# Finishing the output by token groups, and norm scales and offsets in ACT's copies

## The chip, the core and the metric

The kernel runs on one core of a Trainium2 chip. The metric is the device time of one execution in microseconds, the median of several runs. Lines (L1816) and times in us from the first instruction are those of the profile of the kernel before.

## What is computed

Two blocks run one after the other on x of 8 x 512 x 128 (batch, token, channel), each of the form `x = x + s(norm(x)) * silu(g(norm(x)))`. In the first, s is a scan over the tokens and g a local attention with a gated network; the change leaves that alone. In the second block both halves begin with norms that have a scale and an offset:

```python
# s: the attention-like half, n is the norm of xn with scale ln_g and offset ln_b
n  = _ln(x, ln_g, ln_b)
W1 = _mlp(n, h1_w1, h1_b1, h1_w2, h1_b2)
W2 = _mlp(n, h2_w1, h2_b1, h2_w2, h2_b2)
...
out = x + _mlp(_ln(x1, ln_g, ln_b), fm_w1, fm_b1, fm_w2, fm_b2)
# g: attention over the 8 batch rows of a token, then 8 experts with top-2 gates
hn  = layernorm(x, ln1_w, ln1_b)
qkv = hn @ in_proj_w.T + in_proj_b
...
hn2    = layernorm(x1, ln2_w, ln2_b).reshape(s * b, h)
logits = hn2 @ router_w.T
hmid   = gelu(einsum('th,ehf->tef', hn2, w1))
y      = einsum('tef,efh->th', hmid * gates[:, :, None], w2)
return x1 + y
```

## The kernel before, in words

The program is written engine by engine: each of TensorE (PE), VectorE (DVE), ScalarE (ACT), GpSimd (POOL) and SyncE (SP) has its own list of instructions in the order of the code, with semaphores between them (a wait stands on the instruction's own engine and holds up all that is behind it there). There is no scheduler. `meet` lets all engines wait for one another. Everything is float32; a matmul shows as two records.

The second block begins at about 971 us. Its **head** does batch 0 without overlap: POOL multiplies the first block's output by its gate (`gate_y`, L831), PE turns it (`turn_sg`, L2177), DVE adds it to x (`block_out`, L1603), takes statistics (L1585, L1589), POOL forms the reciprocal root (L824, L826), DVE norms (`x1_normed` and `z_normed`, L1597), PE turns the norm z (`turn_z`, L2203) into bank 0, ACT copies it to `zT` (`copy_z`, L1169), and PE projects it to q, k, v (`project_z`, L2211). The scales of the norms are folded into the weights there (`add_biases`, L1563 to L1566, and `add_expert_biases`, L1570 to L1573, on DVE: `w_up`, `inpT`, `m_up` and `routT` are multiplied by the scale), and the offsets into biases, by products of weights with the offset (PE L2185, L2187, L2192, L2193; DVE widens two offsets for them, L1556 and L1557).

Then come eight turns over the batches (`l1_turn`, the middle ones in a hardware loop): up products (L2198) with Gelu on ACT (L1165), two projections, a 512 x 512 product masked to a triangle, two further norms, and the next batch's head.

The **expert stage** takes the tokens in eight groups of 4 batch rows x 128 tokens (m = 0 to 3, h = 0 to 1; g = 2m + h, the middle four in a hardware loop over m). In `group`, PE goes through e = 0 to 9: for expert e two up products (L2326) into one of four banks, and for expert e - 2 the down products (L2335); ACT takes Gelu (L1249); DVE adds the gated result to `e_acc` in `rot_raw` (L1816). Between them the next group is prepared: POOL stages its attention (L859, L863), PE turns and projects it (L2240, L2246), DVE adds and takes statistics (L1695 to L1702), POOL forms the root (`e_rstd_of`, L867, L869), DVE norms (`e_normed`, L1709), PE turns the norm (L2252), ACT copies it (`copy_e_z`, L1197), PE routes (L2258), DVE makes gates (L1714 to L1741). Attention over the batch rows for the group after that runs on POOL (products, L846, L853) and DVE (sums, L1655, L1677), with its exponentials on ACT (L1185, L1189; Exp and Gelu lie in different tables, so each change costs a table load). POOL's last work for a group is to copy its `e_acc` into the k part of `qkv` (`store`, L874).

The **final stage** stands behind `meet` 5: per block m of tokens, all eight batch rows, ACT takes Silu of what was stored, DVE multiplies by `s_out` and adds `x1`, and SP writes 512 KB:

```python
for m in range(MT):                                   # ACT, L1272
    v = qkv[:, m, :, P:2 * P]
    act.activation(v, v, ACT.Silu).then_inc(z_silu_done.sem, 1)
```

Of the kernel before, what the change touches and what calls it, by code (L numbers as in the profile page):

```python
# [75 lines left out]
def build(nc, I, out):  # L76
    with ExitStack() as ctx:
# [236 lines left out]
        fin = cut(2, NB, P)  # L314
        fo = cut(2, NB, P)
# [26 lines left out]
        def wait_alone(eng, semaphore, value):  # L342
# [87 lines left out]
        projections_turned, projections_copied, norm_bias_widened, bias_products_done = (  # L430
            sem(n) for n in ("projections_turned", "projections_copied", "norm_bias_widened", "bias_products"))
# [3 lines left out]
        gate_silu_done, biases_added = sem("gate_silu_done"), sem("biases_added")  # L435
# [129 lines left out]
        def _(sp):  # L565
# [81 lines left out]
        def _(pool):  # L647
# [304 lines left out]
        def _(act):  # L952
# [208 lines left out]
            def gelu_up(b, n, k, j):  # L1161
# [3 lines left out]
                act.activation(hid[:, k % 2, j], bank[4 + n % 2][:, :], ACT.Gelu, bias=up_bias[:, k * KT + j:k * KT + j + 1]).then_inc(mlp_gelu_done.sem, 1)  # L1165
# [1233 lines left out]
```

## Time and profile before

| what | value |
|---|---|
| median of 3 runs | 1533.51 us (1530.33 to 1534.64) |
| the profiled execution | 1538.04 us, its span 1536.3 us |
| busy: PE, DVE, POOL, ACT | 1443.0, 1234.6, 968.0, 887.2 us |
| mean granted clock of TensorE | 0.978 of full speed |

The span is the time from the first to the last instruction. An engine's busy time counts its instructions alone. The chain that ended last is followed back from the last instruction to what released each one. In a timeline, "[1.22 <-DVE scratch L1709]" at a row's end means that the engine was idle for 1.22 us ahead of it and that this instruction ended the wait. PEclk is the clock granted to TensorE, 1.00 for 2.4 GHz and 0.50 for 1.2 GHz.

### The profile page before, as it was taken

The numbers are of one execution on the slowest core, as the hardware profiler recorded it, in microseconds if no ns is written. First come the engines' busy times: TensorE is split into PE (matmuls) and PEld (weight loads), VectorE is DVE, ScalarE is ACT, GpSimd is POOL, SyncE is SP. The second block draws the span as 40 slices with busy tenths as digits, with TensorE's granted clock in tenths as the row PEclk, the third lists the DMA queues.
The fourth block names the chain that finished last, engine by engine and source line by source line (L and its number), as shares of the span: only waits on it lengthen the run. The fifth ranks groups of instructions, "written<-read, shape, count | busy, mean of one in ns | idle before, by whom it ended". The sixth has DMA issues, their size and how long they took to land.

```text
span 1536.3 us, 31775 instructions
## 1 busy us (share of the span) xinstructions
PE 1443.0 (94%) x10076; PEld 900.5 (59%) x10076; DVE 1234.6 (80%) x2719; ACT 887.2 (58%) x2111; POOL 968.0 (63%) x1020
## 2 busy tenths in 40 slices
PE   4699999999989999999999989899999998999995
PEld 2366666666644466666666644545555566777764
DVE  5699999999976699999999976556666688887964
ACT  3677877877842578778778732233333443444442
POOL 5699999999931699999999921333244445434410
PEclk9899999999999999999999999699999999999997
DMA  5001101001120011101111160000000000000001
GB/s 150 14 19 32 31 20 31 20 21 31 25 73 0 19 26 26 31 20 31 24 24 24 26 170 0 1 1 1 0 0 0 1 1 1 1 1 0 0 1 55
DMA packets 35676, 36.52 MB, mean 24 GB/s; under 512 B 6207, under 2 KB 25750, under 8 KB 35606
## 3 DMA queue, kind: packets, MB, share of 16 engines
q1 hardware_dynamic: 35524, 35.62, 9.3%
q8 instruction: 37, 0.61, 0.2%
q14 instruction: 33, 0.27, 0.1%
q10 hardware_dynamic: 82, 0.02, 0.0%
HBM read 14.66 MB, written 2.10 MB: 11 GB/s over the span
## 4 chain that ended last, share of the span: by engine, by line
PE 74%; DVE 16%; issue 4%; POOL 3%; ACT 2%; DMA 1%; DVEq 0%; SPq 0%; POOLq 0%; ACTq 0%
PE bank L1923 8%; PE bank L1986 7%; PE bank L2083 7%; PE bank L1961 4%; PE bank L2335 4%; PE bank L2326 4%; PE bank L1937 4%; PE bank L1945 4%; PE bank L1979 3%; PE bank L1928 3%; PE bank L2077 3%; PE bank L2141 3%; PE bank L2152 3%; PE bank L2142 3%; PE bank L2198 3%
## 5 line engine op out<-in xcount | busy, mean ns | idle before, releaser
L1076 ACT ACTIVATE scratch<-bank,big,scratch 128x128 f32<-128x128 f32 x512 | 230.0, 461 | 35.6 <-DVE big L1450 35.6
L694 POOL TENSOR_TENSOR scratch<-scratch,pow_half 128x8 f32<-128x8 f32 x128 | 212.3, 1659 | 11.7 <-POOL scratch L690 2.0
L1001 ACT ACTIVATE scratch<-bank 128x512 f32<-128x512 f32 x192 | 114.9, 598 | 117.8 <-PE bank L1928 95.6
L777 POOL TENSOR_TENSOR big<-big 128x512 f32 (+1 forms) x128 | 163.9, 1281 | 2.9 <-DVE big L1468 2.5
L1249 ACT ACTIVATE scratch<-bank,scratch 128x512 f32<-128x512 f32 x128 | 82.1, 685 | 136.9 <-PE bank L2335 115.4
L1461 DVE TENSOR_TENSOR_SCAN big<-big,bank 128x512 f32<-128x512 f32 x128 | 155.4, 1214 | 2.3
L1923 PE MATMUL bank<-scratch 128*128 128x512 f32 x256 | 138.4, 624 | 6.2 <-ACT scratch L996 5.9
L2335 PEld LDWEIGHTS bank<-scratch 128*128 128x128 f32 x1024 | 124.0, 194 | 30.0 <-issue 23.5
L1986 PE MATMUL bank<-big,scratch 128*128 (+1 forms) x256 | 131.8, 597 | 0.0
L2083 PE MATMUL bank<-big,scratch 128*128 (+1 forms) x256 | 131.1, 594 | 0.0
L2335 PE MATMUL bank<-scratch 128*128 128x128 f32 x1024 | 125.4, 278 | 5.1 <-DVE rot_raw L1816 3.2
L2326 PE MATMUL bank<-scratch 128*128 128x512 f32 x256 | 121.4, 607 | 3.5 <-ACT scratch L1249 2.2
L1454 DVE SCALAR_TENSOR_TENSOR bank<-bank,scratch,big 128x512 f32<-128x512 f32 x128 | 96.5, 754 | 27.9 <-PE bank L1986 27.9
L1816 DVE SCALAR_TENSOR_TENSOR rot_raw<-bank,scratch,rot_raw 128x128 f32<-128x128 f32 x256 | 71.4, 341 | 46.9 <-PE bank L2335 45.8
L1076 ACT ACTIVATION_READ_ACCUMULATOR scratch<-bank,big,scratch 128x1 f32 x512 | 106.1, 207 | 0.0
L1937 PEld LDWEIGHTS bank<-ident,scratch 128*128 128x128 f32 x512 | 61.7, 141 | 74.7 <-issue 32.6
L1468 DVE SCALAR_TENSOR_TENSOR big<-bank,scratch,big 128x512 f32<-128x512 f32 x128 | 96.1, 751 | 2.4
L1448 DVE TENSOR_REDUCE bank<-bank 128x4 f32<-128x512 f32 x128 | 88.7, 693 | 9.6 <-PE bank L2077 5.4
L824 POOL TENSOR_SCALAR scratch<-scratch 128x4 f32<-128x4 f32 x32 | 6.2, 194 | 140.5 <-DVE scratch L1589 139.9
L1165 ACT ACTIVATE scratch<-bank,scratch 128x512 f32<-128x512 f32 x92 | 63.2, 687 | 50.7 <-PE bank L2198 50.7
L1313 DVE TENSOR_REDUCE scratch<-scratch 128x8 f32<-128x512 f32 x128 | 86.9, 679 | 5.3 <-ACT scratch L990 3.9
L2198 PE MATMUL bank<-scratch 128*128 128x512 f32 x184 | 87.6, 608 | 0.0
(252 smaller groups left out, 3424.7 us busy)
## 6 DMA issues: line engine op xcount, KB each, us to landing
scratch<-scratch SPq DMA_DIRECT2D x112, 128.0 KB, 2.3
big<-in_L_attn_x SPq DMA_DIRECT2D x16, 256.0 KB, 4.4
scratch<-in_L_attn_W SPq DMA_DIRECT2D x4, 512.0 KB
scratch<-big SPq DMA_DIRECT2D x16, 128.0 KB, 2.2
out<-scratch SPq DMA_DIRECT2D x4, 512.0 KB, 3.2
scratch<-big SPq DMA_DIRECT2D x16, 127.8 KB, 2.2
scratch<-in_L_ffn_wqkv SPq DMA_DIRECT2D x2, 768.0 KB
scratch<-in_L_attn_h_w SPq DMA_DIRECT2D x4, 256.0 KB
```

The lines of the kernel that those rows point to most:

```text
L694: pool.tensor_tensor(rnorm[:, m % 2, h8], sumsq_c[:, h8], pow_half[:, 0:HEADS], ALU.pow).then_inc(rnorm_done.sem, 1)
L777: pool.tensor_tensor(batch(y_all, b), batch(y_all, b), ch[:, s % 2], ALU.add).then_inc(y_added.sem, 1)
L1001: ins = act.activation(out_ap, in_ap, ACT.Copy)
L1076: ins = act.activation(probs[:, eo, r], bank[4 + eo][:, r * KEYS:(r + 1) * KEYS], ACT.Exp, scale=rnorm[:, m % 2, HEADS + h:HEADS + h + 1], ...
L1461: dve.tensor_tensor_scan(hs, abar[:, s % 2], bank[6][:, :], 0.0, ALU.mult, ALU.add).then_inc(scan_done.sem, 1)
L1923: pe.matmul(bank[w][:, :], hpad[:, WIN + t * P:WIN + (t + 1) * P], wqkv[:, w], start=True, stop=True).then_inc(proj_filled.sem, 1)
L1937: ins = pe.transpose(bank[w][:, r * P:(r + 1) * P], t[:, 0, r * P:(r + 1) * P], ident[:])
L1986: pe.matmul(bank[6][:, :], wbc[:, 0, s % NSH], xt0[:, at], start=True, stop=True).then_inc(scan_b_filled.sem, 1)
L2083: pe.matmul(bank[7][:, :], wbc[:, 1, s], batch(xt0, b), start=True, stop=True).then_inc(scan_c_filled.sem, 1)
L2198: pe.matmul(bank[4 + n % 2][:, :], w_up[:, k, j * P:(j + 1) * P], src, start=True, stop=True).then_inc(mlp_up_filled.sem, 1)
L2326: pe.matmul(bank[2 + n % 4][:, :], m_up[:, e, f * P:(f + 1) * P], e_zT[:, h], start=True, stop=True).then_inc(e_up_filled.sem, 1)
L2335: ins = pe.matmul(bank[6 + x % 2][:, i * P:(i + 1) * P], e_hid[:, x % 2, f, i * P:(i + 1) * P], m_dn[:, x, f], start=(f == 0), stop=(f == 1))
```

## The change

Two parts. In the second block ACT's copies out of the transposes' banks become `Identity` activations with scale and offset per channel (`affine`); the two norms of z with different scales become two copies, `z1T` (new, in `oT`) for the projection and `zT` for the up products. With that the bias products, the scaling of the weights and the added router bias go away. In the expert stage the final stage is taken into the groups: during group g ACT takes Silu of group g - 1 behind its Gelu of e = 3 (`z_silu`), POOL multiplies and adds behind `e_rstd_of` (`finish_group`), and SP writes 256 KB. The last group is finished by ACT and DVE in four pieces of 128 x 128 straight from `e_acc`. `meet` 5 goes.

```diff
 def copy_z(b, n):
     act.wait_ge(z_turned.sem, z_turned.at(b, n + 1))
-    act.activation(zT, bank[0][:, :], ACT.Copy).then_inc(zT_copied.sem, 1)
+    affine(z1T, bank[0][:, :], R_N1W).then_inc(zT_copied.sem, 1)
+    affine(zT, bank[0][:, :], R_G).then_inc(zT_copied.sem, 1)
...
+def affine(dst, src, r):
+    return act.activation(dst, src, ACT.Identity, bias=cols[:, r + 1:r + 2], scale=cols[:, r:r + 1])
...
-act.activation(z2T, bank[1][:, :], ACT.Copy).then_inc(z2T_copied.sem, 1)
+affine(z2T, bank[1][:, :], R_G).then_inc(z2T_copied.sem, 1)
...
-act.activation(e_zT[:, h], bank[0][:, :], ACT.Copy).then_inc(e_zT_copied.sem, 1)
+affine(e_zT[:, h], bank[0][:, :], R_N2W).then_inc(e_zT_copied.sem, 1)
...
-act.activation(e_hid[:, e % 2, f], bank[2 + n % 4][:, :], ACT.Gelu, bias=up_bias[:, 3 * KT + n:3 * KT + n + 1]).then_inc(e_gelu_done.sem, 1)
+act.activation(e_hid[:, e % 2, f], bank[2 + n % 4][:, :], ACT.Gelu).then_inc(e_gelu_done.sem, 1)
...
+def z_silu(g, m, h):
+    act.wait_ge(e_stored.sem, e_stored.at(g, 1))
+    z = z_slot(m, h)
+    act.activation(z, z, ACT.Silu).then_inc(z_silu_done.sem, 1)
...
+        if not first and e == 3:
+            z_silu(g - 1, m if h else m - 1, 1 - h)
+    if not ahead:
+        act.activation(pexp[:, 0, 0:1], pow_half[:, 0:1], ACT.Silu)
+        for i in range(MT):
+            act.wait_ge(e_y_added.sem, e_y_added.at(g, EXP + i))
+            act.activation(z_slot(m, h, i, 1), e_acc[:, h, i:i + 1], ACT.Silu).then_inc(z_silu_done.sem, 1)
...
+def finish_group(g, m, h):
+    wait_alone(pool, z_silu_done.sem, z_silu_done.at(g, 1))
+    z = z_slot(m, h)
+    pool.tensor_tensor(z, z, of_group(s_out, m, h), ALU.mult).then_inc(z_product_done.sem, 1)
+    wait_alone(pool, z_product_done.sem, z_product_done.at(g, 1))
+    pool.tensor_tensor(z, z, of_group(x1, m, h), ALU.add).then_inc(z_final_done.sem, 1)
...
     if ahead:
         e_rstd_of(g + 1)
+    if not first:
+        finish_group(g - 1, m if h else m - 1, 1 - h)
     if pos:
         products_pv(m + 1, h, range(h * HALF, (h + 1) * HALF))
-    store(g, m, h)
+    if ahead:
+        store(g, m, h)
...
-def add_biases():
...
-def add_expert_biases():
...
 def router_logits(g):
     dve.wait_ge(e_router_filled.sem, e_router_filled.at(g, 1))
-    dve.tensor_tensor(lg, bank[1][:, 0:MT * EXP].rearrange("p (i e) -> p i e", e=EXP), rout_b_row.unsqueeze(1).to_broadcast([P, MT, EXP]), ALU.add).then_inc(e_logits.sem, 1)
+    logits = bank[1][:, 0:MT * EXP].rearrange("p (i e) -> p i e", e=EXP)
+    dve.tensor_reduce(lmax, logits, AX.X, ALU.max).then_inc(e_logits.sem, 1)
...
-    dve.tensor_tensor(fin[:, m % 2], so, qkv[:, m, :, P:2 * P], ALU.mult).then_inc(z_product_done.sem, 1)
...
-    dve.tensor_tensor(fo[:, m % 2], fin[:, m % 2], xo, ALU.add).then_inc(z_final_done.sem, 1)
+n, g = MT - 1, 2 * MT - 1
+dve.wait_ge(z_final_done.sem, z_final_done.at(g - 1, 1))
+for i in range(HALF):
+    z = z_slot(n, 1, i, 1)
+    dve.wait_ge(z_silu_done.sem, z_silu_done.at(g, i + 1))
+    dve.tensor_tensor(z, z, of_group(s_out, n, 1, i, 1), ALU.mult).then_inc(z_product_done.sem, 1)
+for i in range(HALF):
+    z = z_slot(n, 1, i, 1)
+    dve.wait_ge(z_product_done.sem, z_product_done.at(g, i + 1))
+    ins = dve.tensor_tensor(z, z, of_group(x1, n, 1, i, 1), ALU.add)
+ins.then_inc(z_final_done.sem, 1)
...
 turn_sg(0, 0)
-for k in range(3):
-    for j in range(KT):
-        n = k * KT + j
-        pe.matmul(bank[5][:, n:n + 1], w_up[:, k, j * P:(j + 1) * P], cols[:, R_B:R_B + 1], start=True, stop=True)
-pe.wait_ge(norm_bias_widened, 1)
-pe.matmul(bank[6][:, 0:3 * P], n1b_wide, inpT, start=True, stop=True).then_inc(bias_products_done, 1)
 turn_sg(0, 1)
...
 turn_z(0, 0)
-pe.wait_ge(biases_added, 1)
 project_z(0, 0, 0)
```

TensorE at the head of the second block, before, from the first `turn_sg` to the first up products (L2177 is `turn_sg`, L2185 to L2193 are the bias products, L2203 `turn_z`, L2211 `project_z`):

```order
L2177 MATMUL bank<-ident,scratch 128x128 x4
L2185 MATMUL bank<-cols,scratch 128x1 x12
L2187 MATMUL bank<-scratch 128x384
L2177 MATMUL bank<-ident,scratch 128x128 x4
L2192 MATMUL bank<-cols,scratch 128x1 x16
L2193 MATMUL bank<-scratch 128x8
L2203 MATMUL bank<-ident,scratch 128x128 x4
L2211 MATMUL bank<-scratch 128x384 x4
L2198 MATMUL bank<-scratch 128x512 x4
```

and now (L2186 is `turn_sg`, L2201 `turn_z`, L2209 `project_z`):

```order
L2186 MATMUL bank<-ident,scratch 128x128 x8
L2201 MATMUL bank<-ident,scratch 128x128 x4
L2209 MATMUL bank<-scratch,oT 128x384 x4
L2196 MATMUL bank<-scratch 128x512 x4
L2270 MATMUL bank<-scratch 128x512 x4
```

The four rows of bias products are gone, and the two `turn_sg` stand next to each other, so eight transposes are one row.

POOL in group 1 of the expert stage, before, from its attention products for the scores (L846) to `store` (L867 and L869 are `e_rstd_of`, L853 the products of the attention over batch rows):

```order
L846 TENSOR_TENSOR scratch<-big 128x768
L846 TENSOR_TENSOR scratch<-big 128x896
L846 TENSOR_TENSOR scratch<-big 128x1024
L867 TENSOR_SCALAR scratch<-scratch 128x4
L869 TENSOR_TENSOR scratch<-scratch,pow_half 128x4
L853 TENSOR_TENSOR prod_low<-oT,big 128x640
L853 TENSOR_TENSOR scratch<-oT,big 128x768
L853 TENSOR_TENSOR scratch<-oT,big 128x896
L853 TENSOR_TENSOR scratch<-oT,big 128x1024
L874 COPY big<-rot_raw 128x4x128
```

and now (L851 is L846 of before, L872 and L874 are `e_rstd_of`, L932 and L934 `finish_group`):

```order
L851 TENSOR_TENSOR scratch<-big 128x768
L851 TENSOR_TENSOR scratch<-big 128x896
L851 TENSOR_TENSOR scratch<-big 128x1024
L872 TENSOR_SCALAR scratch<-scratch 128x4
L874 TENSOR_TENSOR scratch<-scratch,pow_half 128x4
L932 TENSOR_TENSOR big<-big 128x4x128
L934 TENSOR_TENSOR big<-big 128x4x128
L858 TENSOR_TENSOR prod_low<-oT,big 128x640
L858 TENSOR_TENSOR scratch<-oT,big 128x768
L858 TENSOR_TENSOR scratch<-oT,big 128x896
L858 TENSOR_TENSOR scratch<-oT,big 128x1024
L879 COPY big<-rot_raw 128x4x128
```

Two instructions on 512 elements a partition stand behind the root and ahead of the next attention products.

ACT in the same group, before, from its first Gelu (L1249) to the table load for the exponentials (L1193 is `copy_att`, L1197 `copy_e_z`):

```order
L1249 ACTIVATE scratch<-bank,scratch 128x512 x6
L1193 ACTIVATE scratch<-bank 128x512
L1249 ACTIVATE scratch<-bank,scratch 128x512 x6
L1197 ACTIVATE scratch<-bank 128x512
L1249 ACTIVATE scratch<-bank,scratch 128x512 x2
L1185 ACT_TABLE_LOAD
```

and now (L1274 is the Gelu, L1212 `copy_att`, L1218 `z_silu`, L1183 `affine`):

```order
L1274 ACTIVATE scratch<-bank 128x512 x6
L1212 ACTIVATE scratch<-bank 128x512
L1274 ACTIVATE scratch<-bank 128x512 x2
L1218 ACT_TABLE_LOAD
L1218 ACTIVATE big<-big 128x4x128
L1274 ACT_TABLE_LOAD
L1274 ACTIVATE scratch<-bank 128x512 x4
L1183 ACTIVATE scratch<-bank,cols 128x512
L1274 ACTIVATE scratch<-bank 128x512 x2
L1204 ACT_TABLE_LOAD
```

Behind the fourth pair of Gelu stand a table load, the Silu of group 0 and a load back.

## Rows read from the trace of the kernel before

**Rows 1.** The page, part 4: the chain that ended last, its share by engine.

```profile
PE 74%; DVE 16%; issue 4%; POOL 3%; ACT 2%; DMA 1%; DVEq 0%; SPq 0%; POOLq 0%; ACTq 0%
```

**Rows 2.** The chain of waits, 1517 to 1536: start us, us, what.

```profile
1518.00 0.53 DVE rot_raw L1816 x2
1531.41 1.23 DVE scratch L1883
```

**Rows 3.** Timeline, 982 to 993: start us, us, engine, line, operation, out<-in, count.

```profile
982.29 0.38 DVE L1589 BATCH_NORM_AGGREGATE scratch<-scratch 128x2 f32<-128x6 f32 x4
983.30 6.83 PE L2192 MATMUL bank<-cols,scratch 128*128 128x1 f32 x32
983.54 0.69 DVE L1603 TENSOR_TENSOR big<-bank,big 128x512 f32<-128x512 f32 x1 [0.87 <-PE bank L2177]
984.38 0.87 DVE L1585 BATCH_NORM_STATS2 scratch<-big 128x6 f32<-128x128 f32 x4
987.90 1.10 DVE L1597 TENSOR_SCALAR scratch<-big,scratch 128x128 f32<-128x128 f32 x4
988.93 4.00 DVE L1597 TENSOR_SCALAR big<-big,scratch 128x128 f32<-128x128 f32 x4
991.54 0.60 ACT L1169 ACTIVATE scratch<-bank 128x512 f32<-128x512 f32 x1 [12.99 <-PE bank L2203]
991.58 1.26 POOL L888 TENSOR_TENSOR scratch<-scratch 128x512 f32<-128x512 f32 x1
992.24 5.46 PE L2211 MATMUL bank<-scratch 128*128 128x384 f32 x8 [0.73 <-issue]
```

**Rows 4.** Timeline, groups 2 (from 1342) and 3 (from 1373) of the expert stage.

```profile
1342.44 1.11 DVE L1709 TENSOR_SCALAR scratch<-rot_raw,scratch 128x128 f32<-128x128 f32 x4 [0.27 <-POOL scratch L869]
1344.15 0.60 PE L2252 MATMUL bank<-ident,scratch 128*128 128x128 f32 x4
1373.90 1.02 POOL L869 TENSOR_TENSOR scratch<-scratch,pow_half 128x4 f32<-128x4 f32 x1
1375.21 1.11 DVE L1709 TENSOR_SCALAR scratch<-rot_raw,scratch 128x128 f32<-128x128 f32 x4
1376.37 0.66 PE L2252 MATMUL bank<-ident,scratch 128*128 128x128 f32 x4 [1.22 <-DVE scratch L1709]
```

**Rows 5.** Timeline, 973.87; then the page, part 6: DMA issues, KB each, us to landing.

```profile
973.87 0.27 ACT L1152 ACTIVATE scratch<-bank 128x128 f32<-128x128 f32 x1
...
scratch<-scratch SPq DMA_DIRECT2D x112, 128.0 KB, 2.3
out<-scratch SPq DMA_DIRECT2D x4, 512.0 KB, 3.2
```

**Rows 6.** Timeline, 1438 to 1451, group 5.

```profile
1438.58 1.27 ACT L1249 ACTIVATE scratch<-bank,scratch 128x512 f32<-128x512 f32 x2 [3.13 <-PE bank L2335]
1443.74 1.88 PE L2326 MATMUL bank<-scratch 128*128 128x512 f32 x4
1448.73 1.28 ACT L1185 ACT_TABLE_LOAD   x1
1450.03 0.63 ACT L1185 ACTIVATE oT<-oT 128x512 f32<-128x512 f32 x1
```

**Rows 7.** All instructions of lines L1597 and L1709: count, ns min/median/max, starts; who waited.

```profile
L1597 DVE TENSOR_SCALAR big<-big,scratch x32: 332/1034/1309, 980.1 to 1180.9; - x20, 128x128 f32<-128x128 f32 x12
...
L1709 DVE TENSOR_SCALAR scratch<-rot_raw,scratch x32: 334/340/348, 1235.3 to 1474.6; 128x128 f32<-128x128 f32 x32
...
  PE bank L2252: 2.4, 2
```

**Rows 8.** Windows: us, busy us (records) by engine, PEclk, DMA share, GB/s.

```profile
992.00:998.00 6.00, 5.76 (x9) 3.10 (x10) 2.86 (x5) 0.14 (x1) 0.84 (x1) 0.50 0.00 0
1303.00:1309.00 6.00, 5.92 (x19) 4.59 (x20) 5.71 (x21) 1.27 (x2) 1.21 (x2) 0.50 0.00 0
1398.00:1401.00 3.00, 3.00 (x6) 1.45 (x5) 2.86 (x5) 0.60 (x1) 3.00 (x4) 0.50 0.00 0
```

More of the change, by code:

```diff
@@ L56 @@
 N_ROWS = R_N2B + 1
+UP_ROWS = (R_H1B1, R_H2B1, R_FMB1)
 class Count:
@@ L270, in prod_of @@
             return place[:, 0:(s + 1) * P]
+        z1T = flat(oT[:, :, :], "r", "t")[:, 3 * SEQ:4 * SEQ]
         smax, ssum, sinv = cut_l1(NB, 16), cut_l1(NB, 16), cut_l1(NB, 16)
@@ L429, in build @@
         second_weights_loaded = sem("second_weights_loaded")
[L430 to L431 removed]
+        projections_turned, projections_copied = (sem(n) for n in ("projections_turned", "projections_copied"))
         sg_ready = count("sg_ready", 1)
@@ L635, in _ @@
                 sp.dma_start(dst, src).then_inc(second_weights_loaded, 16)
-            for nth in range(4, 6):
-                meet(sp, "sp", nth)
+            meet(sp, "sp", 4)
             out_v = out.rearrange("b (m p) d -> p m b d", p=P)
-            for m in range(MT):
-                sp.wait_ge(z_final_done.sem, z_final_done.at(m, 1))
-                sp.dma_start(out_v[:, m], fo[:, m % 2]).then_inc(z_stored[m % 2], 16)
+            for g in range(2 * MT):
+                m, h = g // 2, g % 2
+                sp.wait_ge(z_final_done.sem, z_final_done.at(g, 1))
+                sp.dma_start(out_v[:, m, h * HALF:(h + 1) * HALF], qkv[:, m, h * HALF:(h + 1) * HALF, P:2 * P]).then_inc(z_stored[g % 2], 16)
             for s in z_stored:
-                sp.wait_ge(s, 16 * MT // 2)
+                sp.wait_ge(s, 16 * MT)
         @block.gpsimd
@@ L1163, in gelu_up @@
                 act.wait_ge(mlp_up_filled.sem, mlp_up_filled.at(b, n + 1))
-                act.activation(hid[:, k % 2, j], bank[4 + n % 2][:, :], ACT.Gelu, bias=up_bias[:, k * KT + j:k * KT + j + 1]).then_inc(mlp_gelu_done.sem, 1)
+                act.activation(hid[:, k % 2, j], bank[4 + n % 2][:, :], ACT.Gelu, bias=cols[:, UP_ROWS[k] + j:UP_ROWS[k] + j + 1]).then_inc(mlp_gelu_done.sem, 1)
+            def affine(dst, src, r):
+                return act.activation(dst, src, ACT.Identity, bias=cols[:, r + 1:r + 2], scale=cols[:, r:r + 1])
             def copy_z(b, n):
                 act.wait_ge(z_turned.sem, z_turned.at(b, n + 1))
-                act.activation(zT, bank[0][:, :], ACT.Copy).then_inc(zT_copied.sem, 1)
+                affine(z1T, bank[0][:, :], R_N1W).then_inc(zT_copied.sem, 1)
+                affine(zT, bank[0][:, :], R_G).then_inc(zT_copied.sem, 1)
             def gelu_t(b):
@@ L1234, in tail_mlp @@
                     act.wait_ge(e_up_filled.sem, e_up_filled.at(0, 2 * TAIL_E - KT + j + 1))
-                    act.activation(hid[:, 0, j], bank[2 + j][:, :], ACT.Gelu, bias=up_bias[:, 2 * KT + j:2 * KT + j + 1]).then_inc(e_gelu_done.sem, 1)
+                    act.activation(hid[:, 0, j], bank[2 + j][:, :], ACT.Gelu, bias=cols[:, UP_ROWS[2] + j:UP_ROWS[2] + j + 1]).then_inc(e_gelu_done.sem, 1)
             def group(m, h, ahead, pos, first=False):
@@ L1269, in _ @@
             group(MT - 1, 1, False, False)
-            meet(act, "act", 5)
-            for m in range(MT):
-                v = qkv[:, m, :, P:2 * P]
-                act.activation(v, v, ACT.Silu).then_inc(z_silu_done.sem, 1)
         @block.vector
@@ L1792, in _ @@
             x1_statistics(0, 1)
-            add_biases()
             z_normed(0, 0)
             x1_normed(0, 1)
+            dve.wait_ge(second_weights_loaded, 16 * len(second_list))
             project_qkv(0, 0, 0)
-            add_expert_biases()
             l1_turn(0, False, True, True)
@@ L1817, in group @@
                                                        op0=ALU.mult, op1=ALU.add)
-                    ins.then_inc(e_y_added.sem, 1)
+                        if not ahead and e == EXP - 1:
+                            ins.then_inc(e_y_added.sem, 1)
+                    if ahead or e < EXP - 1:
+                        ins.then_inc(e_y_added.sem, 1)
                     if first:
```

61 lines of the change are left out of this document (16 added, 45 removed).

## The prediction

> **What bounds the kernel now.** I read the page first: on the one core the chain that ends last runs over TensorE for most of its length, with VectorE second [rows 1]. A cut on ACT, POOL or SP pays only where that chain passes through it, so I then read the chain of waits at the places that the change edits.
>
> At the end [rows 2] VectorE's last expert sum is over at 1518.00 + 0.53 = 1518.53, and TensorE has nothing left to do. The store, the meeting of all engines, a table load, ACT's Silu, VectorE's products and sums and the output transfers follow one another to 1536.3: 17.8 us in which each engine waits for the one ahead.
>
> At the head of the second stage [rows 3] the first projection of z (L2211) begins at 992.24. It waits for ACT's copy (991.54), this for four transposes, and these stand on TensorE behind the expert bias products (L2192, 6.83 from 983.30), although VectorE had z ready at 987.90 + 1.10 = 989.0.
>
> In the expert stage VectorE and TensorE take turns [rows 4]: in group 3 POOL's reciprocal root (L869) ends at 1373.90 + 1.02 = 1374.92, VectorE's four e_normed instructions (L1709) run 1375.21 to 1376.32, and TensorE, idle for 1.22, goes on at 1376.37 with the transposes of e_z (L2252). What delays L1709 there delays the kernel.
>
> **The tail gains 13.2.** Seven of eight groups are now finished during the next group. Of the eighth remain: its Silu pieces, which follow the four sums one by one, the last 0.06 after 1518.53 for about 0.3 (a 128x128 pass from PSUM took 0.27 [rows 5]). The last product: 0.69 for 128x512 [rows 3] and 1.23 for 128x1024 [rows 2] make 1.05 ns an element, so 0.29 for 128x128. Four overlapping sums, 0.8. A transfer of 256 KB instead of 512 KB: between 2.3 (128 KB) and 3.2 to landing [rows 5], so 2.7, and the 0.4 by which the span's end now lies beyond 3.2 after the last VectorE row (1532.64). Together with a semaphore step 4.6, against 17.8. Bounds: a transfer of 2.3 or 3.2, pieces that overlap fully or not: 12 to 14. The eighth group's table load stands right behind its last Gelu, ahead of the sums, and lies beside TensorE's last products.
>
> **The head gains 3.6.** TensorE loses 30 bias products (L2185 to L2193), VectorE two broadcasts, add_biases and add_expert_biases. VectorE's aggregation for z ends at 982.29 + 0.38 = 982.67; block_out of the second batch follows at 983.54 only because its transposes waited on TensorE. Without that: 982.67 + 0.69, statistics 0.87 [rows 3], aggregation 0.38 and three gaps of 0.13 make 985.0, then z_normed, 1.10: 986.1 instead of 989.0. The transposes follow at once, 1.1 at the low clock: 987.2. ACT's copy took 0.60; I allow 0.1 more for its scale and bias operands. The projection starts at 988.1, 4.1 earlier. I take off 0.5, because POOL's root for the second batch now runs beside z_normed (0 to 1.0, as below). The granted clock was half here, 1.2 GHz, until six us into the projections [rows 8]; I let that move along. Bounds 2.5 to 5. The rest of what goes on VectorE was hidden: the chain stays on TensorE well past the projection. So is the second ACT copy per batch (zT behind z1T): only z1T is awaited, and zT has the whole projection, 5.46, to be ready.
>
> **Small terms gain 0.4:** one VectorE instruction less per router call and a Gelu without a bias operand, both on the path about once or twice, at 0.1 to 0.2.
>
> **ACT's addition costs nothing on the path.** Seven groups get a Silu on 128x512 (0.63) and two table loads (1.28 each, [rows 6]), 3.2 us. They stand behind the Gelu pair of e = 3. In group 5 that pair ended at 1438.58 - 3.13 = 1435.45, and the next began at 1438.58 because it waited for TensorE. Load and Silu, 1.91, fit into these 3.13. The load back comes after that wait, so the next pair ends at 1441.13 instead of 1439.85; the banks that it frees are wanted by TensorE's products at 1443.74. Cover 3.9, used 1.28. If the Silu slipped by over 2.6, TensorE would stall.
>
> **POOL's addition costs 6.5.** finish_group puts two 128x512 tensor_tensor instructions right behind the root in the six groups that have a next one; their Silu is done by then (group 5: 1437.4, the root's wait comes later). VectorE starts L1709 in the same moment. The trace has no such pair there, so I take the nearest: L1597 is the same instruction on the same shape. Where POOL ran three tensor_tensors of about 1.27 beside it, to 992.84, four of it took 4.00 instead of 1.10 [rows 3]; over 32 its median is 1034 ns, least 332, most 1309, while L1709 never left 334 to 348 [rows 7]. About one gets through at each boundary of POOL's instructions. Two from 0.1 to 2.75 after the root let the four norms end 3.35 after it instead of 1.4: 1.95 later. TensorE loses what exceeds its slack. In groups 3 and 5 it waits for the norms already (two waits, 2.4 in all, [rows 7]): 1.95 twice. In group 2 it came 0.6 after their end (1342.44 + 1.11 to 1344.15, [rows 4]): 1.4. In the other three it comes later still, and I put 0.3, 0.3 and 0.6. Sum 6.5; bounds 0 (all covered) and 6 x 2.6 = 15.6 (POOL's full time every time).
>
> **The clock costs 4.0.** TensorE's wait in groups 3 and 5 grows from 1.2 to 3.2. Where the trace has such an idle stretch, ahead of 1303, the clock was at 1.2 GHz for the six busy us behind it, and it was so from 1398 to 1401 behind a shorter idle one [rows 8]. Half clock for 3 to 6 busy us costs 1.5 to 3. I take 2.0 for each of two; bounds 0 and 6.
>
> **Sum:** -13.2 - 3.6 - 0.4 + 6.5 + 4.0 = -6.7. The profiled execution took 1538.04, 4.5 over the median 1533.51 of the three runs (1530.33 to 1534.64): 1531.3 on it, 1526.8 on the median.
>
> **Rivals.**
> *POOL's work is hidden after all: 1516.3.* The norms alternate with POOL at little loss, or other work covers it: 1533.5 - 17.2. The 4.00 and the median of 1034 speak against it; for it, that VectorE could find other work meanwhile if its order allowed, and that the two POOL instructions wait for each other, which leaves a gap. Chance 0.17.
>
> *All of it is eaten: 1537.9, no change that can be told.* Six norms pay POOL's full 2.6 and both clock drops cost 3: -17.2 + 15.6 + 6. Against it: only in two groups does TensorE wait for the norms today. Chance 0.15.
>
> *ACT's detour stops TensorE: 1545.* Were the Gelu behind the Silu wanted at once, 3.2 us would go in each of seven groups: 22.4 + 6.5 - 17.2 = +11.7. It decides when the Silu starts over 2.6 us late, say because POOL's store of the group before, for which it waits, is late. Against it: POOL has that store first in its order, ahead of the next group's staging. Chance 0.08. The Trainium skill (ScalarE: Activation LUTs, "Table sets: the hidden batching unit") tells to batch activations by table set, and the change switches fourteen times more; its section "What ACT_TABLE_LOAD costs" puts a switch at 2.66 us, drain included. By that an estimate of 5.9 a group, 42 us in all, would give 1565 uncovered. Here the load's row has 1.28 and the activation starts 0.02 behind it, so the measurement decides.
>
> **How the numbers follow.** Forecast 0.60, by itself 1521 to 1531; rivals 0.17, 0.15 and 0.08. A measurement of this kernel can tell about 0.3%, 4.6 us: faster is under 1528.9, slower over 1538.1. Faster: 0.17 + 0.85 x 0.60 = 0.68. Slower: 0.08 and a little of the second rival, 0.10. The rest is 0.22. The range takes in most of the first rival and a third of the second: 1515.5 to 1533.
>
> **What would show it.** Right: about 4.6 from the last expert sum to the end; the first projection some 3.6 earlier behind the stage's first transposes; e_normed at 700 to 900 ns a piece, with finish_group beside it; half clock behind the transposes of groups 3 and 5; TensorE never waiting for ACT behind the Silu. Wrong: e_normed still at 340 ns (the first rival), TensorE waiting for the Gelu of e = 4 (the third), or a tail over 7.

## The result and the profile after

The changed kernel took 1525.23 us (median of 11 runs, 1520.79 to 1532.11) against 1533.42 (11 runs of the kernel before beside it, 1530.33 to 1534.85): a ratio of 0.9953, 95% interval 0.9941 to 0.9964, so 5.5 to 9 us less, 8.2 by the medians. The forecast was 6.7 less.

The profiled execution is the shortest of the eleven, 1520.79, its span 1519.1 at a granted clock of 0.989. That of before was 4.5 above its median, so the two spans differ by 17.2, twice what the medians say. I therefore compare stretches, each from one row to the next, and say where the clock makes the difference.

Chain that ended last, share by engine, to compare with [rows 1]:

```profile
PE 71%; DVE 18%; issue 5%; POOL 3%; ACT 2%; ACTq 0%; DVEq 0%; DMA 0%; POOLq 0%; PEldq 0%
```

TensorE still leads, and VectorE's share went up by two points. The end, as the chain of waits (start us, us, what), to compare with [rows 2]; then the timeline there, and the page's row on the output transfers:

```profile
1513.54 0.75 DVE rot_raw L1822 x3
...
1514.32 0.34 DVE rot_raw L1822
1514.66 0.80 DVE big L1887 x4
...
1515.87 0.40 DVE big L1891 x2
```

```profile
1511.12 1.28 ACT L1290 ACT_TABLE_LOAD   x1
...
1513.92 1.08 ACT L1293 ACTIVATE big<-rot_raw 128x128 f32<-128x128 f32 x4 [1.30 <-DVE rot_raw L1822]
...
1516.30 0.38 SPq L646 DMA_DIRECT2D out<-big  x1
```

```profile
out<-big SPq DMA_DIRECT2D x8, 256.0 KB, 2.3
```

The last expert sum ends at 1514.66 and the program at 1519.1: 4.4, where before it was 17.8. The table load for the last Silu stands at 1511.12, ahead of the last sums, and costs nothing. The four Silu pieces follow the sums, then products, sums, one transfer of 256 KB.

The head, timeline, to compare with [rows 3] (L1605 is L1597 of before, L1183 `affine`, L2201 `turn_z`, L2209 `project_z`):

```profile
980.68 0.66 DVE L1611 TENSOR_TENSOR big<-bank,big 128x512 f32<-128x512 f32 x1
...
982.51 0.38 DVE L1597 BATCH_NORM_AGGREGATE scratch<-scratch 128x2 f32<-128x6 f32 x4
982.81 1.08 DVE L1605 TENSOR_SCALAR scratch<-big,scratch 128x128 f32<-128x128 f32 x4
...
983.37 1.01 POOL L831 TENSOR_TENSOR scratch<-scratch,pow_half 128x4 f32<-128x4 f32 x1
...
983.95 1.11 PE L2201 MATMUL bank<-ident,scratch 128*128 128x128 f32 x4 [6.99 <-DVE scratch L1605]
...
985.11 0.78 ACT L1183 ACTIVATE oT<-bank,cols 128x512 f32<-128x512 f32 x1 [8.40 <-PE bank L2201]
...
985.78 0.77 ACT L1183 ACTIVATE scratch<-bank,cols 128x512 f32<-128x512 f32 x1
...
985.93 5.28 PE L2209 MATMUL bank<-scratch,oT 128*128 128x384 f32 x8 [0.87 <-ACT oT L1183]
```

`turn_z` now waits for VectorE (6.99), not VectorE for TensorE. From the stage's first `turn_sg` to the first projection it takes 973.31 to 985.93 = 12.62; before it was 975.16 to 992.24 = 17.08. So the head gained 4.46. `z_normed` (982.81) took 1.08 for four although POOL's root (983.37) lay beside it.

Group 3 of the expert stage, timeline, to compare with [rows 4] (L874 the root, L932 and L934 `finish_group`, L1717 `e_normed`, L2250 the transposes of e_z); then all of L1717 and who waited for it:

```profile
1366.48 1.02 POOL L874 TENSOR_TENSOR scratch<-scratch,pow_half 128x4 f32<-128x4 f32 x1
...
1367.47 1.27 POOL L932 TENSOR_TENSOR big<-big  x1
...
1367.79 2.81 DVE L1717 TENSOR_SCALAR scratch<-rot_raw,scratch 128x128 f32<-128x128 f32 x4
1369.01 1.26 POOL L934 TENSOR_TENSOR big<-big  x1 [0.27 <-POOL big L932]
...
1370.66 0.66 PE L2250 MATMUL bank<-ident,scratch 128*128 128x128 f32 x4 [2.96 <-DVE scratch L1717]
```

```profile
L1717 DVE TENSOR_SCALAR scratch<-rot_raw,scratch x32: 333/342/1350, 1226.9 to 1472.0; 128x128 f32<-128x128 f32 x32
...
  PE bank L2250: 9.8, 6
```

The four `e_normed` take 2.81 instead of 1.11, and TensorE waits 2.96 instead of 1.22. Over the stage it waits six times, 9.8 in all; before, twice and 2.4 [rows 7].

### The profile page after: what moved, and what is told of

Read it like the earlier page. It is cut to its first block, busy times and chain, and to the rows that moved or that the text cites. A ratio compares the mean times of both kernels' runs of the same rounds, so it can differ in the third digit from the quotient of the medians.

```text
span 1519.1 us, 31706 instructions
## 1 busy us (share of the span) xinstructions
PE 1424.5 (94%) x10016; PEld 883.6 (58%) x10016; DVE 1230.0 (81%) x2699; ACT 904.9 (60%) x2141; POOL 983.3 (65%) x1033
## 4 chain that ended last, share of the span: by engine, by line
PE 71%; DVE 18%; issue 5%; POOL 3%; ACT 2%; ACTq 0%; DVEq 0%; DMA 0%; POOLq 0%; PEldq 0%
PE bank L1932 8%; PE bank L1995 7%; PE bank L2092 7%; PE bank L1970 4%; PE bank L1946 4%; PE bank L1954 4%; PE bank L1988 4%; PE bank L1937 4%; PE bank L2086 3%; PE bank L2334 3%; PE bank L2150 3%; PE bank L2161 3%; PE bank L2151 3%; PE bank L2325 3%; PE bank L2196 3%
## 5 line engine op out<-in xcount | busy, mean ns | idle before, releaser
L1015 ACT ACTIVATE scratch<-bank 128x512 f32<-128x512 f32 x192 | 114.9, 598 | 118.4 <-PE bank L1937 96.3
L1274 ACT ACTIVATE scratch<-bank 128x512 f32<-128x512 f32 x128 | 70.6, 596 | 113.2 <-PE bank L2334 89.1
L1179 ACT ACTIVATE scratch<-bank,cols 128x512 f32<-128x512 f32 x92 | 63.2, 687 | 46.9 <-PE bank L2196 46.9
```

What stands on the lines that cost most here:

```text
L1015: ins = act.activation(out_ap, in_ap, ACT.Copy)
```

## The experiments

Twelve runs in three sets (e1 to e4, e5 to e8, e9 to e12); each set has its own runs of the kernel before on the same chip, so I compare by ratios. The column "less" is (1 - ratio) x 1533.5.

| run | median us | before beside it | ratio (95%) | less |
|---|---|---|---|---|
| changed kernel | 1525.2 | 1533.4 | 0.9953 (0.9941 to 0.9964) | 7.2 |
| e1 groups only | 1529.8 | 1532.9 | 0.9975 (0.9964 to 0.9986) | 3.8 |
| e2 affine only | 1529.0 | 1532.9 | 0.9971 (0.9960 to 0.9982) | 4.4 |
| e3 finish late | 1514.6 | 1532.9 | 0.9885 (0.9870 to 0.9899) | 17.6 |
| e4 no finish | 1515.8 | 1532.9 | 0.9889 (0.9875 to 0.9904) | 17.0 |
| e5 changed again | 1529.5 | 1535.2 | 0.9954 (0.9938 to 0.9971) | 7.1 |
| e6 half late | 1520.2 | 1535.2 | 0.9901 (0.9886 to 0.9915) | 15.2 |
| e7 late, no Silu | 1516.6 | 1535.2 | 0.9880 (0.9865 to 0.9894) | 18.4 |
| e8 groups, late | 1521.0 | 1535.2 | 0.9903 (0.9889 to 0.9917) | 14.9 |
| e9 late, Silu twice | 1515.6 | 1533.7 | 0.9887 (0.9868 to 0.9906) | 17.3 |
| e10 late, Gelu bias | 1516.1 | 1533.7 | 0.9882 (0.9865 to 0.9899) | 18.1 |
| e11 behind norms | 1517.0 | 1533.7 | 0.9891 (0.9876 to 0.9907) | 16.7 |
| e12 finish late again | 1517.3 | 1533.7 | 0.9892 (0.9877 to 0.9907) | 16.6 |

The profiles give the length of each group: from POOL's staging copy for the next group (`stage`, L859 of before) to the one after it, in us, the last from group 6's copy to the end of the last expert sum.

| group | before | e1 | e2 | changed | e5 | e3 |
|---|---|---|---|---|---|---|
| 0 | 21.89 | 21.88 | 21.37 | 21.36 | 21.37 | 21.36 |
| 1 | 39.98 | 40.17 | 38.60 | 40.15 | 40.17 | 38.53 |
| 2 | 28.80 | 30.19 | 28.78 | 30.18 | 30.18 | 28.79 |
| 3 | 36.40 | 39.78 | 36.39 | 38.11 | 41.03 | 36.43 |
| 4 | 30.48 | 30.23 | 28.79 | 30.25 | 30.26 | 28.80 |
| 5 | 36.32 | 39.39 | 36.32 | 38.02 | 39.48 | 36.35 |
| 6 to last sum | 55.01 | 55.56 | 54.82 | 55.37 | 55.38 | 54.81 |

### One part alone: e1 and e2

e1 has the change's edits on `z_silu`, `finish_group`, the last group, the output and `meet` 5; e2 has all others, from `affine` to the bias products. Against the changed kernel, e1 and then e2, the main lines:

```diff
-affine(z1T, bank[0][:, :], R_N1W).then_inc(zT_copied.sem, 1)
-affine(zT, bank[0][:, :], R_G).then_inc(zT_copied.sem, 1)
+act.activation(zT, bank[0][:, :], ACT.Copy).then_inc(zT_copied.sem, 1)
...
+pe.wait_ge(biases_added, 1)
 project_z(0, 0, 0)
```

```diff
-if not first:
-    finish_group(g - 1, m if h else m - 1, 1 - h)
...
+for m in range(MT):
+    v = qkv[:, m, :, P:2 * P]
+    act.activation(v, v, ACT.Silu).then_inc(z_silu_done.sem, 1)
```

> The first part alone: the final stage by groups, with the bias products, scaled weights and plain copies of before. My theory: the tail from the last expert sum to the end is 4.4 us instead of 17.8 (13.4 gained), and POOL's two finish instructions beside e_normed cost about 8 over six groups: 5 under the kernel before, about 1528, with e_normed at 2.7 to 3.0 us for its four pieces, and the first projection of the second stage still 21 us behind the stage's first transposes. Rival (POOL's work costs nothing, the tail is worth less than thought): 1528 too, but then e_normed does not delay TensorE's transposes. Rival (the changed kernel owes its gain to the second part): no change, 1533.

> The second part alone: scales and offsets in ACT's copies, no bias products, and the final stage of before behind the meeting of all engines. My theory: the first projection comes 4.5 us earlier behind the stage's first transposes, a few tenths come from the router calls, nothing is lost: 4 to 5 under the kernel before, about 1529, and the 17.8 of the tail stay. Rival (the head's gain is eaten later by POOL or VectorE, which set the middle turns): within 1 of before, 1533, although the projection is earlier.

e1 took 3.8 less, e2 4.4, each by its ratio; the sum of 8.2 is within the interval of the whole. In e1 the first projection stands 17.07 behind the first `turn_sg`, as in the kernel before (17.08; the 21 in my expectation was wrong). The tail is 4.4, and `e_normed` takes 2.7 to 3.0, as my theory said; the rival with the norms undisturbed is out, and so is that of no change, as the interval is 2.1 to 5.5 less. That it gained less than 5 fits the clock, which fell twice in the expert stage of its profile (below), but that is the longest of its nine executions. In e2 the head is 12.67 and the tail 17.8, and the time is what I expected; its rival is out (interval 2.8 to 6.1).

By the times the two parts add up. By the groups they do not quite: in groups 1 and 4 POOL's work costs 0.2 and -0.2 beside the bias products (e1 against before) and 1.55 and 1.46 without them (the changed kernel against e2). The reason is given with the forecast's step on POOL, below.

### Moving or removing POOL's work: e3, e4, e11, e12

e3 and e12:

```diff
+if ahead and not pos:
+    wait_alone(pool, e_z_done.sem, e_z_done.at(g + 1, 1))
-if not first:
-    finish_group(g - 1, m if h else m - 1, 1 - h)
 if pos:
     products_pv(m + 1, h, range(h * HALF, (h + 1) * HALF))
+if not first:
+    finish_group(g - 1, m if h else m - 1, 1 - h)
```

> The changed kernel with finish_group moved on POOL behind the products of the attention over batch rows; where a group has no such products it waits for e_normed to end. My theory: the cost of 8 came from POOL's two instructions beside e_normed alone, so e_normed is back at 1.1 us for four pieces and the time is 6 to 8 under the changed kernel, 1517 to 1519. Rival (POOL's instructions hurt whatever VectorE does beside them): e_normed at 1.1, but the time within 2 of the changed kernel, 1523 to 1527.

> The kernel with the late finish_group once more, to compare with on the same chip. It took 1514.6 against 1532.9 before (0.9885). Theory: 0.987 to 0.990 again, e_normed at 1.1 us for four pieces, no low clock behind the norms of groups 3 and 5. Rival (its four runs were lucky with the clock): 0.993 or more.

e4, in `finish_group`:

```diff
-pool.tensor_tensor(z, z, of_group(s_out, m, h), ALU.mult).then_inc(z_product_done.sem, 1)
+pool.sem_inc(z_product_done.sem, 1)
...
-pool.tensor_tensor(z, z, of_group(x1, m, h), ALU.add).then_inc(z_final_done.sem, 1)
+pool.sem_inc(z_final_done.sem, 1)
```

> The changed kernel without POOL's product and sum in finish_group: groups 0 to 6 are written without s_out and x1, only their semaphores are counted. My theory: 8 under the changed kernel, 1517, with e_normed at 1.1 us for four pieces; what the kernel with a late finish_group takes beyond this one is the price of its POOL work at the other place. Rival (the changed kernel's groups are longer for another reason: the Silu on ACT, the output transfers, the clock): within 2 of the changed kernel, 1523 to 1527.

e11, in `finish_group`, whose place stays (`g` is the finished group there, so g + 2 is the one being normed):

```diff
-def finish_group(g, m, h):
+def finish_group(g, m, h, ahead):
+    if ahead:
+        wait_alone(pool, e_z_done.sem, e_z_done.at(g + 2, 1))
     wait_alone(pool, z_silu_done.sem, z_silu_done.at(g, 1))
```

> The changed kernel with finish_group left where it is in POOL's order, ahead of the products of the attention over batch rows, but waiting until e_normed has ended. My theory: what cost 8 was that it ran beside e_normed; behind it, POOL is only 1.1 + 2.7 later with those products, which have to wait for their exponentials anyway: within 1.5 of the kernel with the late finish_group in the same call. Rival (the products are then late for VectorE's sums, and these for the next group): 4 to 8 over it, no better than the changed kernel.

All four take 16.6 to 17.6 less than before, about 10 better than the changed kernel, a little more than the 6 to 8 that I expected. e12 repeats e3, with 0.9892 within its 0.987 to 0.990. Timeline of e3, group 3 (L1719 is `e_normed`, L2252 the transposes, L1687 VectorE's sums of attention), and of e4 the row that answers to L1687:

```profile
1363.69 1.02 POOL L874 TENSOR_TENSOR scratch<-scratch,pow_half 128x4 f32<-128x4 f32 x1
...
1365.00 1.11 DVE L1719 TENSOR_SCALAR scratch<-rot_raw,scratch 128x128 f32<-128x128 f32 x4
...
1366.16 0.66 PE L2252 MATMUL bank<-ident,scratch 128*128 128x128 f32 x4 [1.25 <-DVE scratch L1719]
...
1379.44 4.98 DVE L1687 TENSOR_REDUCE oT<-scratch 128x128 f32<-128x768 f32 x3
...
1379.94 1.27 POOL L932 TENSOR_TENSOR big<-big  x1
...
1381.49 1.27 POOL L934 TENSOR_TENSOR big<-big  x1 [0.27 <-POOL big L932]
```

```profile
1381.86 4.94 DVE L1684 TENSOR_REDUCE oT<-scratch 128x128 f32<-128x768 f32 x3
```

`e_normed` is back at 1.11, TensorE's wait at 1.25. The same two POOL instructions now stand at 1379.94 and 1381.49, beside VectorE's reductions (L1687), and those take 4.98, against 4.94 with no POOL work at all (e4). So the price hangs on what VectorE does beside them. From one group's staging copy to the next the changed kernel and e3 differ by 1.6, 1.4, 1.7, 1.45 and 1.7 in groups 1 to 5 and by 0.6 from group 6's to the last sum: 8.4, with no low clock in those stretches beyond one near 1295 that both have. e2, which has neither POOL's pair nor ACT's Silu in its groups, is within 0.1 of e3 in every group: at the later place the pair costs nothing. The 1 to 2 by which the times differ more than 8.4 is put down to the clock (e5, below), but not shown. e11 shows that one wait is enough: the products behind it still wait 4.29 for their exponentials in group 3.

### Half of it: e6

```diff
     pool.tensor_tensor(z, z, of_group(s_out, m, h), ALU.mult).then_inc(z_product_done.sem, 1)
+
+def finish_rest(g, m, h):
+    z = z_slot(m, h)
     wait_alone(pool, z_product_done.sem, z_product_done.at(g, 1))
     pool.tensor_tensor(z, z, of_group(x1, m, h), ALU.add).then_inc(z_final_done.sem, 1)
...
 if pos:
     products_pv(m + 1, h, range(h * HALF, (h + 1) * HALF))
+elif ahead:
+    wait_alone(pool, e_z_done.sem, e_z_done.at(g + 1, 1))
+if not first:
+    finish_rest(g - 1, m if h else m - 1, 1 - h)
```

> The changed kernel with finish_group split: the product stays behind the root, beside e_normed, and the sum goes behind the products of the attention over batch rows. My theory: VectorE's pieces get through one at each boundary of POOL's instructions, so with one such instruction of 1.27 instead of two the four pieces take 1.6 to 1.9 instead of 2.7 to 3.0, and groups 1 to 5 lose about 0.4 each instead of 1.4 to 1.7: 2 over the kernel with all of finish_group late (1514.6), so 1516 to 1518. Rival (VectorE is only slowed in proportion, to a third of its speed while POOL runs): four pieces take 2.0 to 2.4, and 1518 to 1520.

Timeline of e6, group 3 (L932 the product, L1724 `e_normed`, L2257 the transposes); then, of the changed kernel, the pieces of L1717 that were running between 1367.7 and 1368.0, and those between 1369.6 and 1370.4 (count, ns min/median/max):

```profile
1369.24 1.26 POOL L932 TENSOR_TENSOR big<-big  x1
...
1369.56 1.80 DVE L1724 TENSOR_SCALAR scratch<-rot_raw,scratch 128x128 f32<-128x128 f32 x4
...
1371.42 0.66 PE L2257 MATMUL bank<-ident,scratch 128*128 128x128 f32 x4 [1.95 <-DVE scratch L1724]
```

```profile
L1717 DVE TENSOR_SCALAR scratch<-rot_raw,scratch x1: 1031/1031/1031, 1367.8 to 1367.8; 128x128 f32<-128x128 f32 x1
...
L1717 DVE TENSOR_SCALAR scratch<-rot_raw,scratch x2: 334/841/1348, 1369.0 to 1370.3; 128x128 f32<-128x128 f32 x2
```

With one POOL instruction the four pieces take 1.4 to 2.0 over the groups, 1.80 here, and end 0.86 behind POOL's end (1370.50); e6 gains 15.2 on the kernel before, 1.4 to 2.4 short of e12 and e3, which is 1518.3 by its ratio, at the edge of my 1516 to 1518. By the groups it is 0.7, 0.4, 0.7 and 0.7 over e3 in groups 1, 2, 3 and 5 (39.23, 29.16, 37.12, 37.03), somewhat more than my 0.4; group 4 is 1.7 over (30.47), with TensorE at 1.2 GHz in its profile from about 1393 to 1398. With two, one piece is held for 1.03, until L932 ends; then two start around the gap of 0.27 ahead of L934, one of 0.33, and the next is held for 1.35 until 1370.3. So a piece waits for the whole of POOL's instruction, and none is slowed in proportion: the rival's mechanism is out, though the time alone would fit its 1518 to 1520. POOL's own rows stay at 1.26 to 1.29 in all of these.

### ACT's detour: e7 and e9

Both are edits of e3. In e7:

```diff
-z = z_slot(m, h)
-act.activation(z, z, ACT.Silu).then_inc(z_silu_done.sem, 1)
+act.sem_inc(z_silu_done.sem, 1)
```

In e9, ahead of the Silu:

```diff
+act.activation(spare[:, 2 * h:2 * h + 1], pow_half[:, 0:1], ACT.Silu)
+act.activation(spare[:, 2 * h + 1:2 * h + 2], pow_half[:, 0:1], ACT.Gelu)
 act.activation(z, z, ACT.Silu).then_inc(z_silu_done.sem, 1)
```

> The kernel with the late finish_group, and without ACT's Silu and its two table loads in groups 1 to 7; groups 0 to 6 are written as y without the Silu, times s_out plus x1. My theory: ACT's detour lies beside TensorE's products, so the time stays within 1 of the kernel with the late finish_group, 1513.6 to 1515.6. Rival (the detour holds up TensorE): 3.2 less in each of seven groups that is not covered, up to 22, so clearly under 1513.

> The kernel with the late finish_group, and on ACT ahead of each group's Silu one more Silu and one more Gelu of a single element: two more table loads in each of seven groups, 2.6 plus two short instructions of about 0.2. The prediction said that the detour has 3.9 of cover behind the Gelu of e = 3 and uses 1.28 of it. My theory: 3.0 more then stands 0.4 over the cover, so 0 to 3 over the kernel with the late finish_group in the same call, with a wait of TensorE for a Gelu (L1276 there) in some groups. Rival (there is no cover worth the name, each microsecond of ACT counts): 3 in each of seven groups, 21.

Neither changes the time beyond its interval: 18.4 and 17.3 less than before, e3 and e12 17.6 and 16.6. Timeline of e9, group 5 and, in the last row, group 7 (L1221 to L1223 the two short activations and the Silu, L1279 the Gelu, L2330 the up products), then what waited for L1279 in e9, and for the same line (L1276) in e3:

```profile
1427.25 1.28 ACT L1221 ACT_TABLE_LOAD   x1
...
1428.75 1.28 ACT L1222 ACT_TABLE_LOAD   x1
...
1430.26 1.28 ACT L1223 ACT_TABLE_LOAD   x1
...
1431.55 0.63 ACT L1223 ACTIVATE big<-big  x1
...
1432.20 1.28 ACT L1279 ACT_TABLE_LOAD   x1
...
1433.49 2.06 ACT L1279 ACTIVATE scratch<-bank 128x512 f32<-128x512 f32 x4
...
1435.87 1.88 PE L2330 MATMUL bank<-scratch 128*128 128x512 f32 x4
...
1499.84 1.12 PE L2330 MATMUL bank<-scratch 128*128 128x512 f32 x2 [1.08 <-ACT scratch L1279]
```

```profile
  PE bank L2330: 2.7, 2
```

```profile
  PE bank L2327: 1.6, 1
```

Four loads lie behind one another, yet TensorE's waits for that Gelu grow by only 1.1 in the whole program. The cover is larger than I said: with 6.2 of detour from 1427.25 to 1433.49 the next up products do not wait, and so in every group but the last. In group 7 the same detour makes them wait 1.08 (at 1499.84), and from group 6's copy to the last sum e9 takes 56.2 where e12 takes 54.8; the cover there is some 5. So of my 0 to 3 about 1.4 stands in the profile and nothing in the medians; the step in it, "0.4 over the cover", was wrong.

### The clock: e5, and the bias operand: e10

e5 is the changed kernel without an edit. e10 is e3 with a column of zeros as an operand:

```diff
-act.activation(e_hid[:, e % 2, f], bank[2 + n % 4][:, :], ACT.Gelu).then_inc(e_gelu_done.sem, 1)
+act.activation(e_hid[:, e % 2, f], bank[2 + n % 4][:, :], ACT.Gelu, bias=spare[:, 1:2]).then_inc(e_gelu_done.sem, 1)
```

> The changed kernel once more, for its spread. Its eleven runs lay between 1520.8 and 1532.1 with a granted clock of 0.989 to 0.983, the profiled one (1520.8) being the fastest. My theory: the spread is clock lost behind TensorE's waits for e_normed in the expert stage, so a profile at about 1525 shows one or two low stretches of 2 to 4 us, costing 1.4 to 2 each, behind the norms of group 3 or 5, as the profile of the first part alone did (1380 to 1384, 1448 to 1452), and none elsewhere that the fastest lacks. Rival (the spread comes from the first stage or the head): no low stretch in the expert stage beyond the one at 1294 to 1298, and the difference stands before 1210.

> The kernel with the late finish_group, with a bias operand (a column of zeros) at the experts' Gelu, which takes 0.69 instead of 0.60 by the two kernels' rows. My theory: 0.09 more for each of 128 instructions lies beside TensorE's products, except at a few places: 0 to 1 over the kernel with the late finish_group in the same call, and G1's stage-to-stage stretch stays 38.5 long. Rival (the slower Gelu is what makes TensorE wait and the clock drop at 1302 to 1309 and 1396 to 1401, as in every profile with bias products): 2 to 4 over it, with those two low stretches back.

The profile of e5 is of one of the longer executions: 1531.75, clock 0.982, its span 9.9 over that of the first profile. Windows behind the norms of groups 3 and 5 in the profile of the changed kernel, then the same places in e5, and 898 to 904 there (us, busy us (records) of PE, PEld, DVE, ACT, POOL, PEclk, DMA share, GB/s); last, e5's transposes of group 3:

```profile
1370.50:1374.50 4.00, 3.84 (x23) 2.89 (x24) 3.93 (x6) 0.78 (x1) 0.00 (x0) 1.00 0.22 66
1438.50:1442.50 4.00, 3.48 (x20) 2.53 (x21) 3.93 (x6) 0.78 (x1) 0.12 (x1) 1.00 0.23 66
```

```profile
1376.00:1380.00 4.00, 3.82 (x8) 2.26 (x9) 3.93 (x6) 0.78 (x1) 0.00 (x0) 0.50 0.23 66
1447.00:1451.00 4.00, 3.53 (x8) 2.10 (x9) 3.93 (x6) 0.78 (x1) 0.08 (x1) 0.57 0.23 66
898.00:904.00 6.00, 4.53 (x14) 3.08 (x14) 2.90 (x13) 1.11 (x3) 0.23 (x2) 0.50 0.46 135
```

```profile
1376.18 1.11 PE L2250 MATMUL bank<-ident,scratch 128*128 128x128 f32 x4 [2.95 <-DVE scratch L1717]
```

TensorE idles for 2.95 or 2.96 in both, at both places. Behind it the granted clock stays at 2.4 GHz in the one and is 1.2 GHz in the other (0.50 and, over four us, 0.57), where 8 records pass instead of 23 and 20. That makes group 3's stretch 2.9 longer (41.0 against 38.1) and group 5's 1.5 (39.5 against 38.0): 4.4. A third profile with such waits (2.90 and 2.89), e1, has it at both places too, 1.7 and 1.4. So theory and rival each had half: 4.8 of e5's 9.9 stands ahead of the first projection, where TensorE was at 1.2 GHz from about 897 to 905, in code that the change leaves alone, and in the shortest execution was not. None of the eleven profiles without waits of that length has a low stretch behind those norms.

e10 took 18.1 less, as e3. The low stretches near 1040 and 1398 did not come back, and the one in group 1 is as short as in e3 (3.4 us, from 1298; before has 6.8, from 1302). The slower Gelu (0.69) costs nothing that the times show. What brings the stretches of before is left open, and they are not tied to the bias products: e1's profile, with them, lacks the one at 1398, and e6's, without them, has one from 1393, behind a TensorE wait of 2.06 for the staging copy. In the changed kernel the same wait takes 2.03 and no low stretch follows.

### The first part with a late finish: e8

e1 with the move of e3.

> The first part alone with the late finish_group: the final stage by groups, with the bias products, scaled weights and plain copies of before. My theory: the tail of 4.4 instead of 17.8 is worth 13.4 and nothing is lost for it, so 13 to 14 under the kernel before, 1519.5, and the second part is worth the 5 from there to 1514.6 (4.5 at the head, a few tenths in the groups). Rival (the second part also takes clock drops away, at 1038 in the middle turns and about 1302 in group 1, as the profiles without bias products suggest): 1522 to 1524, so that the second part is worth 7 to 9.

14.9 less (interval 12.7 to 17.0): the tail's 13.4, nothing lost. Against e3 and e12 that leaves 1.7 to 2.7 for the second part, which gave 4.4 in e2; the intervals are too wide to tell these from my 5. The rival's 7 to 9 does not stand in the times. Its clock drops do stand in e8's profile, the longest of its four executions: it has the low stretches near 1040, 1302 and 1398 as before has them, and its groups 1 and 4 take 40.00 and 30.48, 1.5 and 1.7 over e3. Whether the three shorter executions had them, no profile shows.

## Why the forecast was near, and which steps missed

**The tail** was forecast at 4.6 and is 4.4: 13.4 gained, 13.2 foretold. Its parts are as said, and the transfer's 2.3 is the lower bound of the 2.3 to 3.2 given.

**The head** was under-sized: 3.6 against 4.46. The 0.5 taken off for POOL's root beside `z_normed` did not come (1.08 for four), and statistics and norm ended some 0.35 earlier than summed.

**The small terms**, 0.4, are 0.5 in one place: from group 0's staging copy to group 1's, 21.89 before, 21.35 to 21.37 in all kernels with the second part. e10 shows that it isn't the Gelu's operand; which of the second part's other edits it is, no run tells.

**POOL's addition** was the right mechanism at the wrong size: 8.4 against 6.5 (e3). The two groups named, 3 and 5, cost 1.7 each, not 1.95; group 2 cost the 1.4 foretold, group 6 the 0.6. The step that failed is "in the other three it comes later still, and I put 0.3, 0.3": groups 1 and 4 cost 1.6 and 1.45. Their slack was read from a profile in which TensorE was at 1.2 GHz shortly before those norms [rows 8], and so came late. Against that profile the two groups are 0.2 longer and 0.2 shorter, no more than foretold; but in the changed kernel the low clock is gone from group 4 and half as long in group 1, and the 1.45 and 1.7 that this would have given back (before against e3) went to the norms. At 2.4 GHz it comes 0 to 0.5 behind the norms (what they are longer, 1.6 and 1.9, less what it costs), and each delay beyond that counts. The boundary rule itself, one piece a boundary, was a little too strict: two pieces start around the gap between the two instructions and one gets through in it, so the norms ended 3.10 behind the root (1367.50 to 1370.60), not 3.35.

The Trainium skill (SBUF — State Buffer, "Who interferes with whom") says that VectorE and GpSimd have a port pair of SBUF in common which one of them holds for a whole instruction while the other stands still, that a `tensor_scalar` can come under this, and that a `tensor_reduce` on this chip never does. The runs agree: pieces of 1.03 and 1.35 us beside POOL's 1.27 where they take 0.34 alone, and reductions of 4.98 against 4.94. The runs show who waits for whom; that the ports are the reason, no run here shows by itself.

**ACT's addition** costs nothing on the path, as foretold; e7 shows it, and so do the equal groups of e2 and e3. Its cover was under-sized: 3.9 was foretold, and e9's 6.2 of detour fits in every group but the last, where 1.08 of it shows. The third rival is out. The Trainium skill (ScalarE: Activation LUTs, "What ACT_TABLE_LOAD costs") puts a switch at 2.66 us with its drain; in e9 four loads and three activations from 1427.25 to 1433.49 take 6.24, and the rows' own durations (4 x 1.28, 0.63, 0.20, 0.20) make 6.15, so no drain of that size is seen here.

**The clock** was put at 2.0 for each of two groups, 4.0. Behind those norms it is 0 in the profile of the changed kernel and 4.4 in e5: the same wait, with and without. With what the stretches show, -13.4 - 4.5 - 0.5 + 8.4 = -10.0 without the clock and -5.6 with it; measured were -8.2 by medians, -7.2 by the ratio, between the two. By subtraction the clock took 1.8 to 2.8 of the 4.0, but no run measures that. The forecast also counted only clock that is lost. The profile of before has low stretches near 1040 and 1398 that neither profile of the changed kernel has, and in group 1 one of 6.8 us where theirs are 3.4 long, so some clock comes back too; how often an execution of either kernel has which of these stretches stays open. The forecast's -6.7 thus owes its nearness in part to luck, to errors against each other: POOL 1.9 too cheap, the clock 1 to 2 too dear, head and tail 1.1 too low.

**The rivals.** "POOL's work is hidden after all" named 1516.3, which is what e3 and e12 reach by their ratios (1515.9 and 1516.9), once POOL's work stands elsewhere; in the kernel as changed it is not hidden. "All of it is eaten" fell: 8.4 is about half of its 15.6.

## What to carry to other kernels

Work moved onto an idle engine is free only beside the right neighbour: look at which instruction of which engine runs in the slot, not at how idle the engine is; here one place cost 8.4 and another, 15 us later in group 3, nothing. A slack read from one profile holds for the clock of that stretch; where the clock was low, work out the time with no slack as well. And a short tail that is serial over all engines is worth more than it looks, if its pieces can go one group earlier.

## What was not expected of the hardware

The same TensorE wait of 2.9 to 3.0 us was followed by 1.2 GHz in two profiles (e1, e5) and by 2.4 GHz in a third, at both places each time. Executions of the changed kernel spread over 11 us, and the two that were profiled differ by that and by a low stretch near 900; those of the kernel with the late finish spread over 2.4 (clock 0.987 to 0.989 in e3 and e12, 0.982 to 0.989 in the changed kernel), though e12's profile has the stretch near 900 too. Two of VectorE's 128 x 128 pieces start around a gap of 0.27 us between two POOL instructions, and POOL's own stay at 1.26 to 1.29. It can go the other way: in the kernel before, a root of POOL's (L826, from 986.25) took 1.77 instead of 1.01 beside a VectorE `tensor_scalar` of 1.01 (L1566, from 986.98). A Gelu with a bias operand takes 0.69 instead of 0.60 for 128 x 512, and the copy with scale and offset operands 0.78, where the prediction allowed 0.70.
